# A twelve-phase decoder: thresholds pushed by TensorE, expert sums without staging, and fewer overwritten matmuls

**Profiler page.** One profiled execution on the slowest core, in us unless ns is written; L12 is line 12 of the kernel. 1 busy time (PEld: TensorE's weight loads), 2 busy tenths in 40 slices (PEclk: granted clock), 3 DMA queues, 4 the chain that ended last, 5 costly groups with the idle time before them and its releaser, 6 DMA issues. The chain is left out here.

```text
span 8256.9 us, 110776 instructions
## 1 busy us (share of the span) xinstructions
PE 7085.1 (86%) x38895; PEld 3121.9 (38%) x38895; DVE 5368.8 (65%) x8319; ACT 3438.1 (42%) x5970; POOL 3058.7 (37%) x2426
## 2 busy tenths in 40 slices
PE   7998899999678799999697999999999956676855
PEld 6786222222243343443322434443344321222344
DVE  4554888888434466666474666666666667888744
ACT  2332577777322244444253444444444421222421
POOL 1110000000000188888102888888888932000000
PEclk9998899999797899999898999999999977788956
DMA  1000000000000111010001110111011000000000
GB/s 34 2 2 9 10 9 8 7 9 4 33 1 10 28 30 43 14 42 1 20 7 28 30 43 17 41 30 43 27 30 38 5 11 3 1 0 0 0 4 12
DMA packets 64501, 141.19 MB, mean 17 GB/s; under 512 B 18265, under 2 KB 33057, under 8 KB 59394
## 3 DMA queue, kind: packets, MB, share of 16 engines
q1 hardware_dynamic: 63586, 134.00, 6.3%
q10 hardware_dynamic: 384, 0.39, 0.0%
HBM read 77.88 MB, written 33.95 MB: 14 GB/s over the span
## 5 line engine op out<-in xcount | busy, mean ns | idle before, releaser
L1043 POOL TENSOR_TENSOR l2x_acc<-l2x_acc,l2x_PR 128x512 f32<-128x512 f32 (+1 forms) x1430 | 1840.1, 1320 | 248.5 <-ACT l2x_PR L1282 243.7
L1282 ACT ACTIVATE l2x_PR<-l2x_ring_b 128x512 f32<-128x512 f32 x1632 | 910.6, 598 | 1040.9 <-PE l2x_ring_b L1155 1032.8
L1369 DVE TENSOR_REDUCE l2x_mx<-l2x_ring_a 128x1 f32<-128x1024 f32 x768 | 907.1, 1219 | 352.6 <-PE l2x_ring_a L1112 337.4
L1747 ACT ACTIVATE l0xs_PR<-l0xs_ring_b 128x512 f32<-128x512 f32 x1632 | 886.2, 596 | 436.5 <-PE l0xs_ring_b L1656 430.9
L1779 DVE TENSOR_REDUCE l0xs_mx<-l0xs_ring_a 128x1 f32<-128x1024 f32 x768 | 906.3, 1220 | 237.1 <-PE l0xs_ring_a L1627 231.2
L1043 POOL TENSOR_TENSOR l1x_acc<-l1x_acc,l1x_PR 128x512 f32<-128x512 f32 x710 | 914.4, 1322 | 120.6 <-ACT l1x_PR L1282 118.4
L1166 PE MATMUL l2x_oacc<-l2x_PR,l2x_V 128*64 128x512 f32 x3264 | 780.8, 603 | 0.0
L1282 ACT ACTIVATE l1x_PR<-l1x_ring_b 128x512 f32<-128x512 f32 x816 | 453.6, 598 | 542.8 <-PE l1x_ring_b L1155 538.8
L1155 PE MATMUL l2x_ring_b<-l2x_qb,l2x_kb_ones 66*128 66x512 f16 x1632 | 622.0, 381 | 0.0
L1154 PE MATMUL l2x_ring_b<-l2x_qa,l2x_ka 128*128 128x512 f16 x1632 | 621.0, 381 | 0.4 <-ACT l2x_PR L1282 0.4
L2456 POOL COPY l0f_w_s<-l0f_w_all 128x768 f32 x17 | 14.0, 822 | 1634.3 <-DMA l0f_w_all<-in_l0f_w 1391.9
(11 more groups left out here) (809 smaller groups left out, 11686.8 us busy)
## 6 DMA issues: line engine op xcount, KB each, us to landing
l2x_ka<-l2x_k_parts SPq DMA_DIRECT2D x28, 816.0 KB
l2x_k_parts<-l2x_stage SPq DMA_DIRECT2D x84, 256.0 KB
l2x_kb_ones<-l2x_k_parts SPq DMA_DIRECT2D x14, 816.0 KB
l1x_ka<-l1x_k_parts SPq DMA_DIRECT2D x12, 816.0 KB
l1x_k_parts<-l1x_stage SPq DMA_DIRECT2D x36, 256.0 KB
l0f_w_all<-in_l0f_w SPq DMA_DIRECT2D x1, 6528.0 KB, 18.3
l1x_kb_ones<-l1x_k_parts SPq DMA_DIRECT2D x6, 816.0 KB
l1x_ka<-l1x_stage SPq DMA_DIRECT2D x24, 128.0 KB
```

Source lines behind the costliest of these rows:

```text
L1043: eng.tensor_tensor(to, to, pr, ALU.add).then_inc(summed, 1)
L1282: eng.activation(PR[:, k % NP_, :], ring_b[:, k % RB, :], ACT.Exp, scale=scale).then_inc(e_ready, 1)
L1369: eng.tensor_reduce(m[:, tt, c:c + 1], slot[:, :], AX.X, ALU.max).then_inc(a_free, 1)
L1747: eng.activation(PR[:, k % NP_, :], ring_b[:, k % RB, :], ACT.Exp, scale=scale).then_inc(e_ready, 1)
```

**Starting point.**

| what | us |
|---|---|
| time, median of 3 runs | 8262.72 (8261.99 to 8287.6) |
| the profiled execution's own time | 8258.71 |
| its span | 8256.9 |
| TensorE / VectorE / ScalarE / GpSimd busy | 7085.1 / 5368.8 / 3438.1 / 3058.7 |
| first cross-attention, from 880 | 1277 |
| experts of the first sum, from 2226 | 234 |
| top-32 attention, from 6820 | 1028 |

**Task.**

```python
x = _layernorm(x + _L0_xattn_ref(...))   # 16 heads of 8, softmax over 6404 keys
x = _layernorm(x + _L0_ffn_ref(...))     # 16 experts, each takes its best 128 tokens, and a shared one; GELU(x Wg) * (x Wu) @ Wd
x = _layernorm(x + _L1_xattn_ref(...))   # 8 heads of 64
x = _layernorm(x + _L1_ffn_ref(...))     # 8 experts, the two best per token, with a capacity
x = _layernorm(x + _L2_xattn_ref(...))   # 16 heads of 64
# _L3_xattn_ref: 4 heads of 32, softmax over the 32 best of 6404 keys only
scores = jnp.einsum('bthd,bghd->bhtg', Q, K) / np.sqrt(DH)
topv, topi = jax.lax.top_k(scores, 32)
probs = jax.nn.softmax(topv, axis=-1)
# _L3_ffn_ref: 8 experts of width 128, all of them for every token, weighted by a softmax gate
h = jax.nn.relu(jnp.einsum('bsd,edh->bseh', x, W1) + b1)
out = jnp.einsum('bse,bseo->bso', gate, jnp.einsum('bseh,eho->bseo', h, W2) + b2)
```

**Modification.**

- First cross-attention: overwritten matmuls in 17 of 26 turns of a unit (the 13 even ones and turns 9, 11, 23 and 25) instead of in turns 0 to 23.
- Wide cross-attentions with 51 key tiles: in the last unit VectorE sums every odd tile; before, it summed four tiles and the odd ones of the second half.
- Expert sums: no copy of weights; the loop is unrolled, matmuls read the loaded weights, which come in several transfers, and the output of half an expert is issued two units after its last hidden unit. In the first sum seven of the 68 units are computed between the turns of the router's choice.
- Top-32 attention: the threshold is held in three fp16 parts. For the first three heads ScalarE takes relu(-1e25 * score) and TensorE subtracts that from the score in PSUM, so that the exponential of a score below the threshold is zero and VectorE does not multiply; the last head is done as before. Only the first head's 15 projections come ahead of the first search, the other 58 beside it. The two passes are paced by another rule.

```diff
@@ packed_attention, tensor
+                            if i % 2 == 0 or i in (9, 11, 23, 25):
+                                eng.matmul(slot[:, 0:BANK], kh[:, 0:P], kh[:, 0:BANK], start=True, stop=True)
                             if i < 24:
-                                eng.matmul(slot[:, 0:BANK], kh[:, 0:P], kh[:, 0:BANK], start=True, stop=True)
@@ wide_attention
-    vector_tile = [by_vector(k % nkt) or (k // nkt == U - 1 and nkt > 8 and nkt // 2 < k % nkt < nkt - 1 and k % 2 == 1)
-                   for k in range(n_exp)]
+    shared = lambda u: u == U - 1 and nkt > 8
+    vector_tile = [i % 2 == 1 and i < nkt - 1 if shared(u) else by_vector(i) for u in range(U) for i in range(nkt)]
@@ expert_sum, gpsimd
-                with eng.Fori(0, E) as e:
-                    eng.wait_ge(used, e + 1)
-                    eng.tensor_copy(w_s[:, :], w_all[:, e, :]).then_inc(staged, 1)
@@ expert_sum, tensor
+                def unit(v):
+                    e, u = divmod(v, uses)
+                    hf, c = divmod(u, FC)
+                    if u == 0:
+                        eng.wait_ge(loaded[lot_of(e)], 16)
+                    if v >= 2:
+                        eng.wait_ge(hid_ready, v - 1)
+                    for k in range(2 if glu else 1):
+                        o = k * F + c * P
+                        mm = eng.matmul(gu[:, v % 2, k, :], w_all[:, e, o:o + P],
+                                        env.XT[:, hf * BANK:(hf + 1) * BANK], start=True, stop=True)
+                    mm.then_inc(gu_full, 1)
...
+                def steps():
+                    for v in range(n_units):
+                        unit(v)
+                        for e, hf in outputs_due(v):
+                            output(e, hf)
+                        yield
+                aside = steps()
+                r["tensor"](eng, aside, early)
@@ l0_ffn
-            for _ in range(cap // 8):
+            for turn in range(cap // 8):
+                if turn % 2 == 0 and 0 < turn // 2 <= n_aside:
+                    next(aside)
...
-    expert_sum(env, "l0f", E + 1, 256, True, router, t["l0f_w"])
+    expert_sum(env, "l0f", E + 1, 256, True, router, t["l0f_w"], early=7)
@@ l3_top_by_threshold
+    def paced(first, second):
+        done = 0
+        for k in range(n_second):
+            next(second)
+            q, r = divmod(k + 1, len(slots))
+            turns = len(slots) * q + min(len(slots), -(-r * len(slots) // 10))
+            target = n_first if k == n_second - 1 else min(turns, len(steps))
+            while done < target:
+                next(first)
+                done += 1
@@ tensor
+                    def push(k):
+                        eng.wait_ge(below_ready, h * n_b + k + 1)
+                        eng.matmul(ring_b[:, k % NB, :], minus_ident[:, :], below[:, k % NB, :],
+                                   start=False, stop=True, skip_group_check=True).then_inc(pushed, 1)
...
+                for u in range(n_head):
+                    project(u)
+                eng.wait_ge(pre_done, n_head)
+                eng.wait_ge(const, 1)
+                beside(first_pass(0), others())
...
-                    together(first_pass(h + 1), n_first, second_pass(h), n_second)
-                for _ in second_pass(H - 1):
+                    paced(first_pass(h + 1), second_pass(h))
+                for _ in second_pass(H - 1, by_vector=True):
                     pass
@@ scalar
+                                eng.activation(below[:, k % NB, :], ring_b[:, k % NB, :], ACT.Relu,
+                                               scale=-STEEP).then_inc(below_ready, 1)
+                        if 1 <= k <= n_b and not by_vector:
+                            eng.wait_ge(pushed, h * n_b + k)
+                            exponentials(k - 1)
@@ vector
-                        if k < n_b:
-                            eng.wait_ge(e_ready, h * n_b + k + 1)
+                        if k < n_b and by_vector:
+                            eng.wait_ge(e_ready, h * n_b + k + 1 + NB)
                             pr = PR[:, k % NB, :]
                             eng.scalar_tensor_tensor(pr, ring_b[:, k % NB, :], 0.0, pr, ALU.is_ge,
```

More of the change, by code:

```diff
@@ L2409, in l2_attn, with expert_sum @@
         token_attention(env, "l2a", d ** -0.5, tok, t["l2a_wo4"], causal=False)
-def expert_sum(env, tag, E, F, glu, router, weights, biases=None, route_n=0):
+def expert_sum(env, tag, E, F, glu, router, weights, biases=None, early=0):
     nc = env.nc
@@ L2420, in expert_sum, with outputs_due @@
     cols = (2 if glu else 1) * F + FC * D
-    uses = 2 * FC
+    uses, LAG = 2 * FC, 2
+    n_units = E * uses
+    lots = [(0, 1)] + [(a, min(a + 4, E)) for a in range(1, E, 4)]
+    lot_of = lambda e: next(i for i, (a, b) in enumerate(lots) if a <= e < b)
+    def outputs_due(v):
+        for e in range(E):
+            for hf in range(2):
+                at = e * uses + (hf + 1) * FC - 1 + LAG
+                if at == v or (v == n_units - 1 and at > v):
+                    yield e, hf
     with Phase(env, tag) as ph:
         w_all = ph.sb("w_all", [P, E, cols])
-        w_s = ph.sb("w_s", [P, cols])
         hid = ph.sb("hid", [P, 2, FC, BANK])
@@ L2430, in expert_sum @@
         n = norm_buffers(ph, misc)
-        loaded, staged, used = ph.sem("loaded"), ph.sem("staged"), ph.sem("used")
+        loaded, b_loaded = [ph.sem(f"loaded{i}") for i in range(len(lots))], ph.sem("b_loaded")
         gu_full, act_ready, hid_ready = ph.sem("gu_full"), ph.sem("act_ready"), ph.sem("hid_ready")
@@ L2445, in _ @@
                 if biases is not None:
-                    eng.dma_start(b1_all[:, :], biases).then_inc(loaded, 16)
-                eng.dma_start(w_all[:, :, :], weights).then_inc(loaded, 16)
+                    eng.dma_start(b1_all[:, :], biases).then_inc(b_loaded, 16)
+                for i, (a, b) in enumerate(lots):
+                    eng.dma_start(w_all[:, a:b, :], weights[:, a:b, :]).then_inc(loaded[i], 16)
             @block.gpsimd
             def _(eng):
-                eng.sem_inc(used, 1)
@@ new lines, in output @@
+                def output(e, hf):
+                    eng.wait_ge(hid_ready, e * uses + (hf + 1) * FC)
+                    if e > 0:
+                        eng.wait_ge(y_done, 8 * (e - 1) + 4 * hf + 4)
+                    for q in range(4):
+                        for c in range(FC):
+                            o = cols - FC * D + c * D
+                            mm = eng.matmul(yo[:, hf, q * P:(q + 1) * P], hid[:, hf, c, q * P:(q + 1) * P],
+                                            w_all[:, e, o:o + D], start=(c == 0), stop=(c == FC - 1))
+                    mm.then_inc(y_full, 1)
@@ L2486, in _ @@
+                def steps():
[6 more added lines that the diff above has]
+                r["tensor"](eng, aside, early)
+                for _ in aside:
+                    pass
                 norm_tensor(ph, eng, n)
@@ L2490, in _ @@
                 r["scalar"](eng)
[L2491 to L2502, removed]
+                if biases is not None:
+                    eng.wait_ge(b_loaded, 16)
+                for v in range(n_units):
+                    e, u = divmod(v, uses)
+                    hf, c = divmod(u, FC)
+                    eng.wait_ge(gu_full, v + 1)
+                    if glu:
+                        if v >= 2:
+                            eng.wait_ge(hid_ready, v - 1)
+                        eng.activation(act[:, v % 2, :], gu[:, v % 2, 0, :], ACT.Gelu).then_inc(act_ready, 1)
+                    else:
+                        if e > 0:
+                            eng.wait_ge(y_full, 2 * (e - 1) + hf + 1)
+                        eng.activation(hid[:, hf, c, :], gu[:, v % 2, 0, :], ACT.Relu,
+                                       bias=b1_all[:, e:e + 1]).then_inc(hid_ready, 1)
                 norm_scalar(ph, eng, n)
@@ L2507, in _, with add @@
                 chain = Chain(eng, vec)
-                r["vector"](eng, chain)
-                eng.wait_ge(w_ready, 1)
[L2510 to L2523, removed]
+                def add(e, hf):
+                    eng.wait_ge(y_full, 2 * e + hf + 1)
+                    if e > 0:
+                        eng.wait_ge(y_done, 8 * (e - 1) + 4 * hf + 4)
+                    for q in range(4):
+                        tt = hf * 4 + q
+                        x = env.X[:, tt, :]
+                        eng.scalar_tensor_tensor(x, yo[:, hf, q * P:(q + 1) * P], r["w"][:, tt, e:e + 1],
+                                                 x, ALU.mult, ALU.add).then_inc(y_done, 1)
@@ new lines, in steps @@
+                def steps():
+                    for v in range(n_units):
+                        e, u = divmod(v, uses)
+                        hf, c = divmod(u, FC)
+                        if v == early:
+                            for w in range(early):
+                                for e_, hf_ in outputs_due(w):
+                                    add(e_, hf_)
```

(141 more changed lines are left out.)

64 lines of the change are left out of this document (21 added, 43 removed).

**Outcome.** New time over old: 0.9682, so faster.

The changed kernel takes 8005.41 us (median; 7993.09 to 8043.95) against 8274.96 us for the kernel before on the same chip: ratio 0.9682, 95% interval 0.9642 to 0.9723. The profiled executions differ by 265.6 us (spans 8256.9 and 7991.3).

| stretch | before, us | after, us | difference | forecast |
|---|---|---|---|---|
| first cross-attention | 1275.0 | 1213.8 | -61.2 | -60 |
| first expert sum, with the norm ahead of it | 302.5 | 237.7 | -64.8 | -47 |
| second and third expert sum, from the end of the attention ahead | 545.7 | 500.2 | -45.5 | -39 |
| wide cross-attentions, both | 3206.1 | 3188.6 | -17.5 | -8 |
| top-32: projections and first search | 244.5 | 228.2 | -16.3 | -29 |

The account below looks back on a forecast made before the run. VectorE was taken to bound the top-32 loop before, TensorE after; TensorE the first cross-attention. Loop 111, projections and search 29, experts 86, first cross-attention 60, wide stages 8: 294 us less, 7969; predicted 7970, range 7880 to 8080.

Parts of the forecast that it names:

- First cross-attention, 60 us forecast: First cross-attention: TensorE bounds; nine overwritten matmuls per unit go, two are added, VectorE and ScalarE come close: 60 us less.
- The strongest way to slower: First cross-attention: fewer full matmuls lower the clock for half the stage, some 550 us more, kernel about 8500; slower 0.05.
- Expert sums, 86 us forecast: Three expert stages: no GpSimd copy wait (38.6 us, about half that, 20 us) and early units (8 us): 86 us less.
- The loop of the top-32 attention, 111 us forecast: Top-32 loop: VectorE loses 304 of 408 multiplications, TensorE then bounds; 656 us falls to 545, 111 less.
- Projections beside the first search, 29 us forecast: Ahead of the top-32 loop: 15 of 73 projections stay in front, others woven into the search; 244 to 215 us.
- Last unit of the wide cross-attentions, 8 us forecast: Wide cross-attentions: the last unit of these stages gives some 8 us.

**Why the total came out near the forecast although several of its terms did not.**

The forecast was 7970 us within 7880 to 8080, by 294 us less in five terms; 8005 us were measured, 266 us less in the profiled executions. No single term carries the result. The main cause, some 110 us, is that TensorE no longer stands between the experts, nor, for 12 of these, while the router chooses: with the expert sums alone put back as before, the three stages took 112 us longer and the kernel 8112.75 us. Next come the loop of the top-32 attention, 68 us, where TensorE's idle time fell from 190 to 90 us, and the first cross-attention, 61 us, where it does less work.

- **First cross-attention, 60 us forecast: right.** The step was that TensorE bounds this stage, busy 1178 of 1277 us, and that nine overwritten matmuls fewer and two more per unit give back most of their time until ScalarE and VectorE come close. With the 24 overwritten matmuls of before put back, the stage took 1272.6 us instead of 1213.8. With only the 13 in even turns it took 1219.0: TensorE was busy 28 us less, but waited 34 us longer for ScalarE's exponentials, and its clock dipped to between 0.91 and 0.98 in seven of 29 unit-long windows. Leaving out these four more gave nothing.
- **The strongest way to slower, a lower clock in that stage: it did not come with 17 matmuls.** The rival was that with fewer full matmuls the clock falls to its lower level for half of the stage, some 550 us more. The granted clock stayed at 0.98. The dips with 13 show that such a fall can happen; they were a few per cent in single units, far from half of the stage. More was not steadier, either: with the 24 of before two unit-long windows stood at 0.96, with 17 none.
- **Expert sums, 86 us forecast, 110 measured: right in kind, too small.** The prediction took TensorE's wait for GpSimd's copy of the weights, 38.6 us in the first sum, as the whole price of standing still there. It was not. In the loop TensorE stood 2.4 us per expert (0.82 us of it the copy itself, most of the rest VectorE's last additions, which the copy waited for), and in about every third expert its granted clock, 1.00 otherwise, fell to 0.87. In the unrolled loop it is 1.00 throughout. For the same matmuls the idle time fell by 38.7 us, just as the row of waits said, and the busy time by another 13.9, of which some 10 are the clock. Without the seven early units the stage took 249.7 us instead of 237.7, in a single run: they are worth 12.0 us where 8 were forecast. The second sum gave 25 us where about half of 38.6 was forecast, the third 21 where 20 were. Leaving out the copy, unrolling the loop and issuing the output later were not run one by one. The Trainium skill, in "TensorE: Matmul & The Clock Gate", section "HAM oscillation — how this bites in real kernels", tells of waits for a DMA, some 3 to 5 us between bursts of matmuls, that drop TensorE to its lower clock, so that the next burst begins cold. This trace shows the same after shorter waits, 2.4 us, though not after each: the first 16 matmuls of a turn that was hit took 8.8 us instead of 7.1, its clock was 0.87, and it was 1.00 once the waits were gone.
- **The loop of the top-32 attention, 111 us forecast, 68 measured: the step that failed.** That VectorE's multiplication bounds the loop before, and that TensorE bounds it afterwards, was right: VectorE fell from 585 to 422 us. What was mis-sized is the rest: over TensorE's 465 us the prediction left 80 us, to 545, for the added matmul and the stalls that stay, and 124.5 came, to 589.5. TensorE was busy 500 us, 35 more than before although its clock rose from 0.83 to 0.91, and stood for 90. At each of the 24 tile borders it waits 2.1 us on average for a bank that VectorE does not empty while it picks the best of a tile, 50.6 us in all, and the matmuls issued behind wait with it; at two ends of heads, stretches of 17 and 21 us hold 5 to 6 us of TensorE's work, at a clock of 0.50 and 0.56; and in the other windows the clock is granted at 0.88 to 1.00. With the search steps of a tile issued in nine turns instead of ten, the border wait fell to 24.0 us, TensorE's busy time by 21 us as its clock rose from 0.91 to 0.95, and the loop took 537.9 us, below the forecast. So time of the size that was missing, 44.5 us, lay at the borders, about half as waits and half as clock. (The prediction's 304 multiplications are those in its window; three heads hold 306, which does not touch the sum.)
- **What the prediction did not say about that loop: pacing is a condition of the gain.** With the multiplication gone but the search spread evenly as before, the loop took 654.5 us against 657.2 before: the border wait was 4.6 us a tile, 110.3 us in all, and with TensorE's busy time of 517 us it ate nearly all that was saved. The new pacing with the multiplication kept was not run. VectorE's 585 us of work before would not forbid a loop of 589.5 us, so that the multiplication had to go is shown only by the 537.9 us with nine turns, less than 585.
- **Projections beside the first search, 29 us forecast, 16 measured.** The step was that 15 of 73 projections stay in front and that the search grows by VectorE's share of the others. VectorE is busy 176 of the search's 198 us, much as it said; but the 15 projections in front ran at a granted clock of 0.50, where the 73 in a row had run at 0.95, and take about 30 us instead of 20. This is read from the two traces; it was not run by itself.
- **Last unit of the wide cross-attentions, 8 us forecast, 17 measured.** The step was that VectorE takes more of the sums there from GpSimd. In that unit TensorE's one long wait, ahead of the output projection of the unit before, which follows VectorE's addition of that unit's sums, fell from 13.7 us in either stage to 5.4 and 5.3 us. This too is read from the traces alone.

The misses go both ways: the forecast gave 24 us too little to the expert sums and 9 to the wide stages, and 43 too much to the loop and 13 to the search ahead of it; with 7 us that untouched code took longer, some 28 us are left. That the total fits this well is in part luck.

**What to carry to other kernels.**

A wait in TensorE's row is not its whole price: where short gaps come regularly, look at the granted clock turn by turn, since closing a gap can give back the wait and some clock on top (38.7 and some 10 us in the first expert sum, 26.6 and 21 us in the loop of the top-32 attention). When work is taken off the busiest engine, look at what the next one will wait for in order, and where that burst of work stands; the order of issue can decide whether anything is gained at all (654.5, 589.5 or 538 us for the loop of the top-32 attention with the same work). A matmul whose result is overwritten has a price, 0.27 us here, and can have a use: with four fewer per unit the clock dipped in seven windows, and nothing was gained.

**What the runs showed of the hardware.**

TensorE's clock fell after gaps of only 2.4 us, but not after each: it was 0.87 in about every third turn of an otherwise identical loop and 1.00 in the others, and the runs do not show why these. And code that no change touched does not always take the same time: the phase ahead of the first cross-attention took 879 us at a mean granted clock of 0.93, 904 at 0.91 and 928 at 0.87 in profiles of different kernels. The difference is larger than some of the terms above, which is why the parts were compared stretch by stretch and not by the kernels' totals alone.
